# Block scales of a quantised feed-forward made for two tiles at a time, with rounding three steps behind the product

### What is the reference?

```python
def fake_quant_nvfp4(x, global_scale):
    xb = x.reshape(sh[:-1] + (sh[-1] // BLOCK, BLOCK))          # BLOCK = 16
    amax = jnp.max(jnp.abs(xb), axis=-1, keepdims=True)
    sc = jnp.clip(amax / FP4_MAX * global_scale, 0.0, FP8_MAX)  # 6.0, 448.0
    sc8 = sc.astype(jnp.float8_e4m3fn).astype(jnp.float32)
    dq = sc8 / global_scale
    safe_dq = jnp.where(dq == 0.0, 1.0, dq)
    a = jnp.clip(jnp.abs(xb) / safe_dq, 0.0, FP4_MAX)
    q = jnp.sign(xb) * _FP4_VALS[jnp.digitize(a, _FP4_MIDS)]
    return (q * dq).reshape(sh)
...
gate_out = nvfp4_linear(x, gate_w, s_in[0])
up_out = nvfp4_linear(x, up_w, s_in[0])
hidden = jax.nn.silu(gate_out) * up_out
return nvfp4_linear(hidden, down_w, s_in_down[0])
```

### What was edited?

Tiles are paired. The block maxima of tiles 2p and 2p + 1 go into two halves of one tile, and the six scale operations run once for the pair, at twice the width, in the turn of the odd tile (tile 8, the last, has its own at the old width). The rounding moves from tile n - 2 to tile n - 3, the adding from n - 4 to n - 5, and TensorE's and ScalarE's later stages move by one turn too. The gated values get a fourth buffer. GpSimd waits, for an odd tile after the first pair, until the rounding of the tile two before it has ended.

```diff
--- before.py
+++ after.py
@@ -201,13 +201,13 @@
         reg2.restart(B * SLOT + 2 * GT * GW)
         xqT = reg2.cut([P, DC, N], BF16)
         gate = [reg2.cut([P, I0]) for _ in range(2)]
-        hid = [reg2.cut([P, I0]) for _ in range(3)]
+        hid = [reg2.cut([P, I0]) for _ in range(4)]
         hq = [reg2.cut([P, I0], BF16) for _ in range(4)]
         hqT = [reg2.cut([P, IC, P], BF16) for _ in range(2)]
-        ham = [reg2.cut([P, NHB]) for _ in range(2)]
-        hss = [reg2.cut([P, 3, NHB]) for _ in range(2)]
-        hsm = [reg2.cut([P, NHB], BF16) for _ in range(2)]
-        hsb = [reg2.cut([P, 2 * NHB], BF16) for _ in range(3)]
+        ham = [reg2.cut([P, 2 * NHB]) for _ in range(2)]
+        hss = [reg2.cut([P, 3, 2 * NHB]) for _ in range(2)]
+        hsm = [reg2.cut([P, 2 * NHB], BF16) for _ in range(2)]
+        hsb = [reg2.cut([P, 4 * NHB], BF16) for _ in range(2)]
 
         reg2.restart()
         qT = reg2.cut([P, B, SLOT])
@@ -624,9 +624,13 @@
                                         bc(xss[:, 2, t, :].rearrange("p t b -> p (t b)"), 2, BLK),
                                         ALU.mult).then_inc(s_xdiv, 1)
             for t in range(NT):
-                pool.wait_ge(s_hinv, t + 1)
-                v = hid[t % 3].rearrange("p (k b r) -> p k b r", k=PAIRS, r=2)
-                nc.gpsimd.tensor_tensor(v, v, bc(bc(hss[t % 2][:, 2, :], 1, PAIRS), 3, 2), ALU.mult).then_inc(s_hdiv, 1)
+                pool.wait_ge(s_hinv, t // 2 + 1)
+                if t % 2 and t > 1:
+                    pool.wait_ge(s_hq, t - 1)
+                at = NHB * (t % 2)
+                v = hid[t % 4].rearrange("p (k b r) -> p k b r", k=PAIRS, r=2)
+                nc.gpsimd.tensor_tensor(v, v, bc(bc(hss[t // 2 % 2][:, 2, at:at + NHB], 1, PAIRS), 3, 2),
+                                        ALU.mult).then_inc(s_hdiv, 1)
                 if t == NT - 1:
                     ln(2, 0)
             ln(2, 1)
@@ -876,20 +880,20 @@
                 mm.then_inc(s_down, 1)
 
             pe.wait_ge(s_h1, NT)
-            for n in range(NT + 3):
+            for n in range(NT + 4):
                 if n < NT:
                     pe.wait_ge(s_xqT, n // 3 + 1)
                     gate_up(n, 0)
                     gate_up(n, 1)
-                if n >= 3:
-                    transpose_hidden(n - 3)
+                if n >= 4:
+                    transpose_hidden(n - 4)
                 if n in (1, 4):
                     transpose_tokens((n + 2) // 3)
                 if n == 2:
                     pe.wait_ge(s_xqT, 2)
                     transpose_weight(2)
-                if n >= 3:
-                    down(n - 3)
+                if n >= 4:
+                    down(n - 4)
             pe.wait_ge(s_h2, NT)
             ln(2)
 
@@ -1309,7 +1313,7 @@
                 act.wait_ge(s_hdiv, t + 1)
                 if t >= 4:
                     act.wait_ge(s_htr, t - 3)
-                nc.scalar.activation(hq[t % 4], hid[t % 3], ACT.Abs, scale=Q_MAGIC).then_inc(s_habs, 1)
+                nc.scalar.activation(hq[t % 4], hid[t % 4], ACT.Abs, scale=Q_MAGIC).then_inc(s_habs, 1)
 
             def high_part(n, j):
 
@@ -1320,7 +1324,7 @@
                 token_size(g)
             move_tokens(0)
             act.wait_ge(s_alp, 1)
-            for n in range(NT + 4):
+            for n in range(NT + 5):
                 if n < NT:
                     r = slice(0, rows(n))
                     act.wait_ge(s_gu, 2 * n + 1)
@@ -1328,26 +1332,26 @@
                         act.wait_ge(s_hid, n - 1)
                     nc.scalar.activation(gate[n % 2][r, :], ps[r, 2:4, :].rearrange("p a b -> p (a b)"),
                                          ACT.Silu, scale=alp[r, 0:1]).then_inc(s_gate, 1)
-                if n < 3 and n >= 1:
-                    hidden_size(n - 1)
+                if n in (2, 3):
+                    hidden_size(n - 2)
                 if n in (1, 4):
                     move_tokens((n + 2) // 3)
                 if n == 2:
                     move_weight(2)
-                if 0 <= n - 3 < NT:
-                    t = n - 3
+                if 0 <= n - 4 < NT:
+                    t = n - 4
                     act.wait_ge(s_htr, t + 1)
                     if t >= 2:
                         act.wait_ge(s_down, t - 1)
                     nc.scalar.activation(hqT[t % 2][:, :, 0:rows(t)],
                                          ps[:, 6, :].bitcast(BF16).rearrange("p (j n) -> p j n", j=IC)[:, :, 0:rows(t)],
                                          ACT.Copy).then_inc(s_hqT, 1)
-                if n >= 3 and n - 1 < NT:
-                    hidden_size(n - 1)
-                if n == NT + 3:
+                if n >= 4 and n - 2 < NT:
+                    hidden_size(n - 2)
+                if n == NT + 4:
                     norm(2, 0, 0, 4)
-                if n >= 4:
-                    squares(2, n - 4, n - 3)
+                if n >= 5:
+                    squares(2, n - 5, n - 4)
                 if n in (NT, NT + 1):
                     high_part(n - NT, n - NT)
             norm(2, 0, 4)
@@ -1721,36 +1725,38 @@
                 dve.wait_ge(s_whi, n + 1)
                 V.tensor_tensor(wpair_l[j], wpair[j], wpair_h[j].bitcast(F32), ALU.subtract).then_inc(s_wlo, 1)
 
-            for n in range(NT + 5):
-                if n == NT + 3:
+            for n in range(NT + 6):
+                if n == NT + 4:
                     low_part(0, 0)
                     low_part(1, 1)
-                scales, rounding, adding = n < NT, 0 <= n - 2 < NT, 0 <= n - 4 < NT
-                if scales:
-                    am, (a0, a1, a2) = ham[n % 2], [hss[n % 2][:, i, :] for i in range(3)]
-                    low, neg, v, r = hsm[n % 2], hsb[n % 3], hid[n % 3], slice(0, rows(n))
+                tile, rounding, adding = n < NT, 0 <= n - 3 < NT, 0 <= n - 5 < NT
+                scales = tile and (n % 2 == 1 or n == NT - 1)
+                if tile:
+                    half, pair, wide = n % 2, n // 2, NHB * (n % 2 + 1)
+                    am, (a0, a1, a2) = ham[pair % 2], [hss[pair % 2][:, i, 0:wide] for i in range(3)]
+                    low, neg, v, r = hsm[pair % 2][:, 0:wide], hsb[pair % 2][:, 0:2 * wide], hid[n % 4], slice(0, rows(n))
                     dve.wait_ge(s_gate, n + 1)
                     dve.wait_ge(s_gu, 2 * n + 2)
                     V.scalar_tensor_tensor(out=v[r, :], in0=ps[r, 4:6, :].rearrange("p a b -> p (a b)"), scalar=alp[r, 1:2],
                                            in1=gate[n % 2][r, :], op0=ALU.mult, op1=ALU.mult).then_inc(s_hid, 1)
                 if adding:
-                    t = n - 4
+                    t = n - 5
                     dve.wait_ge(s_down, t + 1)
                     add_rows(t, 7 if t % 2 else 0, alp[0:rows(t), 2:3], s_h2)
-                if scales:
+                if tile:
                     dve.wait_ge(s_hid, n + 1)
-                    done_s = mark(V.tensor_reduce(am, v.rearrange("p (k b r) -> p b k r", k=PAIRS, r=2), AX.XY, ALU.max,
+                    done_s = mark(V.tensor_reduce(am[:, half * NHB:(half + 1) * NHB], v.rearrange("p (k b r) -> p b k r", k=PAIRS, r=2), AX.XY, ALU.max,
                                                   apply_absolute_value=True))
                 if rounding:
-                    w = n - 2
-                    x, q = hid[w % 3], hq[w % 4]
+                    w = n - 3
+                    x, q = hid[w % 4], hq[w % 4]
                     dve.wait_ge(s_habs, w + 1)
                     done_r = mark(V.scalar_tensor_tensor(out=x, in0=q, scalar=Q_FLOOR, in1=x, op0=ALU.max, op1=ALU.add))
                 if scales:
                     after(done_s)
-                    if n >= 2:
-                        dve.wait_ge(s_hdiv, n - 1)
-                    done_s = mark(V.tensor_scalar(a0, am, gs6[:, 4:5], 448.0, ALU.mult, ALU.min))
+                    if pair >= 2:
+                        dve.wait_ge(s_hdiv, 2 * pair - 2)
+                    done_s = mark(V.tensor_scalar(a0, am[:, 0:wide], gs6[:, 4:5], 448.0, ALU.mult, ALU.min))
                 if scales:
                     after(done_s)
                     done_s = mark(V.tensor_scalar(low, a0, 2.0 ** -6, None, ALU.max))
@@ -1770,15 +1776,15 @@
                 if rounding:
                     after(done_r)
                     q = q.rearrange("p (k c) -> p k c", k=PAIRS)
-                    V.tensor_tensor(q, q, bc(hsb[w % 3], 1, PAIRS), ALU.mult).then_inc(s_hq, 1)
+                    V.tensor_tensor(q, q, bc(hsb[w // 2 % 2][:, 2 * NHB * (w % 2):2 * NHB * (w % 2 + 1)], 1, PAIRS), ALU.mult).then_inc(s_hq, 1)
                 if scales:
                     after(done_s)
                     done_s = mark(V.tensor_scalar(a2, neg[:, 0::2], gil[:, 4:5], 1e-24, ALU.mult, ALU.max))
                     after(done_s)
                     V.reciprocal(a2, a2).then_inc(s_hinv, 1)
-                if n - 4 == LN_PARTS[0][1] - 1:
```

(3 more changed lines are left out.)

### Where does the old version spend its time?

One profiled execution on the slowest core, in us unless ns is written; L12 is line 12 of the kernel. 1 busy time (PEld: TensorE's weight loads), 2 busy tenths in 40 slices (PEclk: granted clock), 3 DMA queues, 4 the chain that ended last, 5 costly groups with the idle time before them and its releaser, 6 DMA issues.

```text
span 627.9 us, 10898 instructions
## 1 busy us (share of the span) xinstructions
PE 517.9 (82%) x3762; PEld 410.5 (65%) x3766; DVE 430.6 (69%) x989; ACT 335.3 (53%) x798; POOL 222.9 (35%) x232
## 2 busy tenths in 40 slices
PE   3979860457637999999989989999888889888996
PEld 2757750133326999999988887667565656566685
DVE  4988998999996366666662347656475556554776
ACT  1588715355447677777742472445454555455630
POOL 2110003042224422222225123766656556665700
PEclk9987976667766999999999999998999799888999
DMA  8980000028000000000000101256565557565676
GB/s 274 381 303 0 1 0 0 1 89 258 3 1 2 26 27 27 27 28 27 1 3 1 51 22 28 81 164 189 177 186 175 156 162 216 152 190 156 199 285 226
DMA packets 43898, 67.38 MB, mean 107 GB/s; under 512 B 11022, under 2 KB 27015, under 8 KB 43716
## 3 DMA queue, kind: packets, MB, share of 16 engines
q1 hardware_dynamic: 36868, 64.62, 32.1%
q0 software_dynamic: 6976, 2.07, 1.6%
HBM read 66.81 MB, written 17.20 MB: 134 GB/s over the span
## 4 chain that ended last, share of the span: by engine, by line
PE 48%; DVE 23%; issue 11%; ACT 6%; DMA 5%; POOL 5%; another core or an unknown queue 2%; SPq 1%; POOLq 0%; DVEq 0%; ACTq 0%
PE ps L1117 7%; PE ps L743 6%; PE ps L745 6%; PE ps L744 5%; PE ps L964 5%; PE ps L750 4%; DMA region<-y_rows 3%; PE ps L921 3%; PE ps L954 2%; PE ps L936 2%; POOL y_rows L703 2%; DVE region L1748 2%; POOL region L694 2%; PE ps L1107 2%
## 5 line engine op out<-in xcount | busy, mean ns | idle before, releaser
L1117 PE MATMUL ps<-region 128*128 128x352 f32 x256 | 93.3, 490 | 7.8 <-issue 4.2
L703 POOL DMA_INDIRECT y_rows<-region x60 | 63.0, 1050 | 55.7 <-ACT region L1445 41.0
L694 POOL DMA_INDIRECT region<-x_rows,region x64 | 68.3, 1068 | 20.2 <-issue 18.3
L743 PE MATMUL ps<-nTh,high 128*128 128x272 f32 (+2 forms) x248 | 73.7, 297 | 0.4 <-ACT region L1381 0.4
L744 PE MATMUL ps<-nTl,high 128*128 128x272 f32 (+2 forms) x248 | 71.1, 287 | 0.0
L1804 DVE TENSOR_TENSOR region<-ps,region 32x136 f32<-32x136 f32 x128 | 38.1, 297 | 39.1 <-PE ps L921 37.6
L1468 ACT ACTIVATE high<-region 88x512 fp32r<-88x512 f32 x64 | 40.4, 631 | 43.1 <-PE ps L745 22.2
L1117 PEld LDWEIGHTS ps<-region 128*128 128x128 f32 x256 | 45.9, 200 | 25.9 <-issue 8.8
L653 POOL COPY region<-region 32x544 f32<-32x544 f32 x32 | 26.4, 826 | 94.9 <-DVE region L1823 93.5
L1952 DVE SCALAR_TENSOR_TENSOR region<-region,ps 128x176 f32<-128x176 f32 x64 | 25.4, 396 | 50.1 <-issue 21.1
L745 PE MATMUL ps<-nTh,pairs_low 128*128 128x272 f32 x192 | 55.0, 287 | 0.0
(11 more groups left out here) (265 smaller groups left out, 1363.3 us busy)
## 6 DMA issues: line engine op xcount, KB each, us to landing
region<-moe_w SPq DMA_DIRECT2D x64, 352.0 KB
region<-moe_w SPq DMA_DIRECT2D x64, 176.0 KB
y_rows<-zrow SPq DMA_DIRECT2D x1, 6528.0 KB, 26.7
region<-y_rows SPq DMA_DIRECT2D x8, 768.0 KB, 10.2
region<-wqkv SPq DMA_DIRECT2D x8, 384.0 KB, 3.0
region<-ffn_w SPq DMA_DIRECT2D x2, 1024.0 KB, 8.2
region<-patches SPq DMA_DIRECT2D x3, 384.0 KB, 8.3
region<-patches SPq DMA_DIRECT2D x1, 1152.0 KB, 10.7
```

The source lines that it names most:

```text
L694: nc.gpsimd.indirect_dma_start(out=xb[m8], out_offset=None, in_=x_rows, in_offset=bass.IndirectOffsetOnAxis(ap=sloti[:, at:at + 1], axis=0 ...
L703: nc.gpsimd.indirect_dma_start(out=y_rows, out_offset=bass.IndirectOffsetOnAxis(ap=sld[m8], axis=0), in_=yb[m], in_offset=None, bounds_che ...
L743: nc.tensor.matmul(out, parts_a[0], parts_b[0], start=first, stop=False)
L1117: mm = nc.tensor.matmul(ps[:, 2 + m % 2, 0:2 * EI], xbT[m % 2][:, c, :], w13[m][:, c, :], start=(c == 0), stop=(c == DC - 1))
```

### How long did it take before?

| what | value |
|---|---|
| time, median of 3 runs (lowest, highest) | 628.44 us (627.24, 631.73) |
| the profiled execution: its own time, and its span | 629.79 us, 627.9 us |
| busy share of the whole span: PE, DVE, ACT, POOL | 82%, 69%, 53%, 35% |
| 121.7 to 138.4 us (start of the stage): busy PE, DVE, ACT, POOL; granted TensorE clock | 10.09, 15.42, 7.76, 4.26 us; 0.78 |
| 138.4 to 174.7 us (five whole turns): the same | 24.61, 35.92, 18.41, 10.65 us; 0.77 |
| 174.7 to 198.4 us (last tiles, layer norm): the same | 12.10, 21.23, 13.85, 6.42 us; 0.59 |
| mean of one, product L1734, largest L1742 | 1.205, 1.216 us |
| rounding L1748, L1759, L1765, L1773 | 1.418, 1.220, 0.420, 0.685 us |
| scales L1753, L1756, L1762, L1768, L1776, L1778 | 0.248, 0.195, 0.220, 0.284, 0.248, 0.553 us |
| division on GpSimd, L629, x9 | 2.128 us |

### What happened to the run time?

Slower: a run takes 0.65% more time than it did.

| | before | after |
|---|---|---|
| time, median of 42 runs (lowest, highest) | 628.32 us (624.38, 634.89) | 632.50 us (628.64, 637.97) |
| ratio of after to before, 95% interval | | 1.0065 (1.0049 to 1.008) |
| profiled execution: its own time, its span | 629.79, 627.9 us | 633.71, 631.6 us |
| stage: start of VectorE's first product to start of its last add | 121.78 to 195.25 = 73.47 us | 120.88 to 198.65 = 77.77 us |

What follows compares the result with a forecast made beforehand. The prediction took VectorE to set the pace where the change acts. Its terms, -2.0 +2.2 +1.0 +0.4 +1.2, summed to about +2.8 us, giving 631.2 us, likely 628.4 to 634.2.

Steps and rivals of the forecast that it cites:

- VectorE sets the pace here: In the changed stage: VectorE takes 7.32 us per product without idle time, so its time passes into the span almost whole.
- The reciprocal hardly gains from being paired: VectorE's scale chain: 128 elements a partition should take about 0.95 us, saving only some 0.15 us a pair.
- a pair of turns saves 0.3 us: VectorE's later turns: net saving about 0.3 us a pair from pairing scales, 1 us over three pairs.
- VectorE idles about 4 us at the start behind ScalarE's order: Start of stage: gate of tile 3 follows size of tile 0 and down weights on ScalarE, so VectorE idles about 4 us.
- the term made of it: Start of stage: about 4 us idle less 3.3 us deferred rounding, counted against the first-pair saving, booked as +2.2 us.
- the saving of the first pair: Start of stage: the first pair, whose scale chain stands alone on VectorE, saves another 1 us.
- The next product but one waits 1 us for TensorE at a low clock: After the start: VectorE's next product but one waits for TensorE's first down product at a low clock, 1 us more.
- the feared case, 636 us: Every short step: TensorE's low-clock chain outlasts VectorE's 6.2 us, 1 us four times, both stalls double; slower by over 1%: 0.06.
- One more rounding stands bare, 0.4 us: End of stage: three roundings stand bare on VectorE instead of two, 0.4 us more.
- Two divisions of GpSimd fall on the last roundings, 1.2 us more: End of stage: two GpSimd divisions of 2.13 us fall beside VectorE's bare roundings, about 1.2 us more.
- The two idle terms: VectorE's waits: +2.2 us at the start behind ScalarE and +1.0 us for TensorE's first down product.
- the other terms: Rest of the sum: -2.0 us saved by pairing, +0.4 us third bare rounding, +1.2 us GpSimd's divisions at the end.

### Why the time came out as it did

The change makes the block scales of two tiles at once in order to save VectorE work, and in the stage, from VectorE's first product to its last add of the residual, VectorE's work fell by 1.8 us (1.22 us up to the product of tile 2, 0.57 us in all the rest). The kernel became slower by 0.65%, about 4.1 us, because VectorE, the engine that sets the pace of the stage, then stood idle 5.0 us more, and two of its rounding operations were held by GpSimd 1.1 us longer than one was before.

**Main cause.** Of the 4.30 us that the stage grew, the largest part, 3.10 us, is one wait at its start. Tiles are counted from 0. The scales of tile 0 now come after tile 1. ScalarE's stream has the size of tile 0 (its scaled absolute value, taken after GpSimd has divided by the scales) ahead of the gate of tile 3; it stood 5.22 us at that size, then moved the down weights (1.92 us), and only then made the gate, although the gate's matmuls had ended on TensorE 6 us earlier. VectorE, which has no tile to round in that turn any more, stood 3.80 us ahead of the product of tile 3 (before, 0.70 us ahead of the product of tile 2 and nothing here, so 3.10 us more). With that gate alone moved ahead of the size, the idle was 0 and the stage took 73.22 us, against 77.77 with the change and 73.47 before it; the ratio of times went from 1.0065 (1.0049 to 1.008) to 1.0026 (1.0002 to 1.005), the median from 632.50 to 629.53 us. With the scales made for one tile at a time and the rounding still three behind, the wait was gone too and the stage took 74.43 us: the pairing, not the depth, made it. The wait is not a chance of one execution: it was 3.80 us again in a run in which only the last two divisions had been cut.

Point by point, of what was forecast (631.2 us, 628.4 to 634.2; measured 632.50):

- *VectorE sets the pace here, and what it loses passes into the time.* Right for the change: stage +4.30 us, time about +4.1.
- *The reciprocal hardly gains from being paired: 64 elements 0.55 us, 32 0.35, so 128 about 0.95; a pair of turns saves 0.3 us.* Right. The row shows 0.95 us, and two turns (a turn is the time from one product to the next) took 14.32 against 14.64 us. The first pair, whose scale operations have no rounding between them, saved 1.22 us where 1 was forecast.
- *VectorE idles about 4 us at the start behind ScalarE's order.* Right in mechanism and nearly in size (3.80 us). **The step that failed is the term made of it:** the forecast set the 3.3 us of rounding that is put off to the end, and the saving of the first pair, against this idle and booked 2.2 us. Its own numbers do not give that: 4 less 3.3 is 0.7, and the saving of the first pair already stands in the 2.0 us that the sum takes off. Nor is a rounding put off a saving: with idle time and holds taken out, VectorE took 4.72 us less from the product of tile 2 to that of tile 8, and 4.15 us more from there to its last add. The idle is lost whole, and the traces show +3.10 us over the 0.70 of before.
- *The next product but one waits 1 us for TensorE at a low clock.* Right mechanism, undersized: 1.87 us, at a granted clock of 0.52 (the level of 1.2 GHz). The low clock alone does not make the wait: in the turn of its first down product the kernel before had a clock of 0.55, and VectorE did not wait. Two things came together, by the rows: the shift by one turn put that down product behind ScalarE's move of the last tokens, so that gate and up ended 7.76 us after VectorE's last product instead of 6.65 us, and without scales VectorE had 6.01 us of work in that turn instead of 7.04. The forecast had not counted the first. With the shift but scales for each tile the wait was 0.45 us. When gate and up of that tile went ahead of the first down product, on top of the moved gate, the wait went from 1.12 us to none. That it did not return in the later short turn (the feared case, 636 us) is also in the trace: from 158.58 to 172.90 us VectorE has no idle time.
- *One more rounding stands bare, 0.4 us.* Bare means with no other operations between its four dependent steps. This is part of the 0.57 us that VectorE's work fell behind the first pair. Three later pairs at the 0.32 us that one of them saved make 0.96 us, which leaves 0.39 us for the bare rounding; this is an estimate from those rows. With the rounding three behind and the scales of each tile by itself, 1.21 us is left for bare work at both ends, in a stage that grew by 0.96 us.
- *Two divisions of GpSimd fall on the last roundings, 1.2 us more.* Right: 1.12 us (held 1.15 + 1.80 us, before 1.83). With those two divisions cut to an eighth the two roundings took 1.36 and 1.23 us instead of 2.37 and 3.03, and the stage lost 2.63 us. The Trainium skill, "SBUF — State Buffer", section "Who interferes with whom", says that a VectorE instruction with two SBUF inputs contends with a GpSimd instruction that reads SBUF, that the port pair they share is an exclusive lock, and that the order of issue decides which of the two is blocked. The rows agree: in all the other turns GpSimd's 2.13 us fell beside the product (one of its two inputs in PSUM), the add (likewise) and the reduction (one input), and none of those was longer for it.

The two idle terms were 1.8 us too small together (3.10 + 1.87 against 2.2 + 1.0) and the other terms together 0.3 us too large (-1.79 + 1.12 against -2.0 + 0.4 + 1.2): that is the 1.5 us from the forecast +2.8 to the stage's +4.3. The forecast time came within 1.3 us of the measured one although this term had no sound working; that part of the agreement is luck, and the range was wide, with its lower end at the time of the kernel before.

What stays open: with the gate moved, the stage is 0.25 us shorter than before the change, but the times still say 1.0026, with an interval from 1.0002; the stage fell by 4.55 us and the median of the times by 2.97. A stage here is from one execution, and executions differ: in one run two products waited 1.64 us for TensorE at the start of the stage, where its granted clock was 0.51 and later 0.75, and what follows the stage took from 430.2 to 434.0 us in the six profiled executions. Whether the repaired order would bring a gain over the kernel before was not settled; at the end of the stage it still has the 2.95 us of held roundings. The wait of GpSimd for the rounding, which comes with the change, was taken out only together with the pairing. It is this wait that puts the division of tile 7 beside the last roundings: GpSimd stood 4.49 us ahead of it. Without the wait the division would start about 175.2 us, beside the rounding of tile 5, which began at 175.53 us and might then be held instead; no run shows which costs more.

### What carries over to other kernels?

Batching small operations to spare the pacing engine also delays the first batch; before counting the saving, follow in each engine's stream what stands behind the operation that waits for that batch, above all in the first turns, where no older work fills the gap. Work that is only put off is not to be set against idle time: count idle and work apart. And a second engine's operation that was placed beside harmless instructions is free only in the steady turns; look where it lands in the tail.

### What did the runs show of the hardware?

- VectorE's reciprocal goes by elements: 0.35, 0.55 and 0.95 us for 32, 64 and 128 elements a partition, about 6 ns an element above the first 32 (0.40 us for 64 more), so pairing saves only about 0.15 us of two. The first scale operation took 0.28 to 0.29 us over 128 elements and 0.24 to 0.26 over 64, so there pairing saves nearly one of the two.
- The hold between GpSimd and VectorE works both ways. GpSimd's last two divisions, at 179.68 us, took 5.19 us together, where the first two, at 128.66 us beside a product and a reduction, took 4.21. The starts and ends of the rows fit this order: the first division kept the first rounding operation waiting, that one kept the second division waiting, and this one kept the second rounding operation waiting. In the run in which those divisions were cut to an eighth, they took 0.43 us each.
